# Query and key tiles of the last attention layer held as two fp32r tiles each, and a score tile made of three fp32r matmuls

**Trace summary.** How to read it: one execution, slowest core, us unless ns; L and a number is a source line. 1 busy time by engine, 2 the same in 40 slices (tenths; PEclk the granted TensorE clock), 3 DMA queues, 4 the chain that set the end, 5 groups by cost and what they waited for, 6 DMA issues and landing times. The chain is left out here.

```text
span 3806.9 us, 73749 instructions
## 1 busy us (share of the span) xinstructions
PE 3455.6 (91%) x22304; PEld 2606.0 (68%) x22304; DVE 2048.9 (54%) x5674; ACT 2183.3 (57%) x5133; POOL 1389.4 (36%) x1722
## 2 busy tenths in 40 slices
PE   7999999999999969999999968988888888888886
PEld 5766767667667658888888856666656565656664
DVE  3444545445455535555555545565656565656665
ACT  4555655555565534444444436666666666666665
POOL 2343333333333410111111114554545454545555
PEclk9999999999999989999999989999999999999999
DMA  2011111121111121111111121111111111111100
GB/s 94 20 65 38 37 38 37 38 73 37 38 37 37 34 98 58 58 61 54 59 58 66 50 88 42 37 37 38 37 38 37 38 37 38 37 38 37 37 18 26
DMA packets 103353, 175.74 MB, mean 46 GB/s; under 512 B 4288, under 2 KB 83392, under 8 KB 102976
## 3 DMA queue, kind: packets, MB, share of 16 engines
q1 hardware_dynamic: 102976, 171.21, 13.1%
HBM read 120.86 MB, written 37.75 MB: 42 GB/s over the span
## 5 line engine op out<-in xcount | busy, mean ns | idle before, releaser
L349 ACT ACTIVATE a_probs<-a_neg_s,a_neg_max 128x512 f32<-128x512 f32 x1280 | 914.4, 718 | 640.6 <-DVE a_neg_max L469 638.2
L469 DVE CUSTOM_DVE_ANT_0 a_neg_s<-a_sc,a_adj 128x512 f32<-128x512 f32 x1280 | 808.6, 687 | 270.4 <-PE a_sc L672 234.6
L263 POOL TENSOR_SCALAR a_probs<-a_probs,a_row_inv,a_row_keep 128x512 f32<-128x512 f32 x768 | 581.1, 769 | 737.6 <-DVE a_row_inv L482 737.5
L683 PE MATMUL a_tp<-a_ident,a_probs 128*128 128x128 f32 x5120 | 722.9, 282 | 118.2 <-ACT a_pt L358 97.6
L683 PEld LDWEIGHTS a_tp<-a_ident,a_probs 128*128 128x128 f32 x5120 | 578.9, 143 | 348.8 <-issue 140.1
L358 ACT ACTIVATE a_pt<-a_tp 128x512 f32<-128x512 f32 x960 | 563.0, 587 | 226.9 <-PE a_tp L683 226.8
L263 POOL TENSOR_SCALAR a_probs<-a_probs,a_row_inv 128x512 f32<-128x512 f32 x512 | 351.6, 701 | 788.2 <-DVE a_row_inv L482 788.1
L672 PE MATMUL a_sc<-a_k_t,a_q_t 32*128 32x512 f32 (+1 forms) x2560 | 484.1, 645 | 38.1 <-issue 37.5
L695 PE MATMUL a_rb<-a_pt,a_v 128*32 128x256 f32 (+1 forms) x5120 | 441.3, 387 | 15.7 <-ACT a_pt L358 14.5
L695 PEld LDWEIGHTS a_rb<-a_pt,a_v 128*32 128x32 f32 (+1 forms) x5120 | 230.0, 121 | 295.6 <-issue 190.6
L869 ACT ACTIVATE ff_tanh<-ff_ring,ff_b_half 128x512 f32<-128x512 f32 x192 | 132.2, 689 | 410.5 <-PE ff_ring L1014 410.5
(11 more groups left out here) (106 smaller groups left out, 5826.2 us busy)
## 6 DMA issues: line engine op xcount, KB each, us to landing
a_adj<-in_adj_dram SPq DMA_DIRECT2D x32, 1024.0 KB, 7.9
a_x_in<-in_x_dram SPq DMA_DIRECT2D x16, 768.0 KB, 6.2
a_y<-in_x_dram SPq DMA_DIRECT2D x16, 768.0 KB, 4.7
attended_dram<-a_y SPq DMA_DIRECT2D x16, 768.0 KB, 3.6
ff_a_in<-attended_dram SPq DMA_DIRECT2D x16, 768.0 KB, 4.4
ff_a_res<-ff_a_in SPq DMA_DIRECT2D x16, 768.0 KB, 3.5
ff_x_res<-in_x_dram SPq DMA_DIRECT2D x16, 768.0 KB, 4.5
layer_dram<-ff_y SPq DMA_DIRECT2D x16, 768.0 KB, 3.6
```

The costliest lines, as they stand in the source:

```text
L263: pool.tensor_scalar(out=place, in0=place, scalar1=row_inv[:, n % 2, k:k + 1], scalar2=row_keep[:, n % 2, k:k + 1] if L.guard else 1.0, op ...
L349: act.activation(probs[:, (4 * n + k) % PR], neg_s[:, (4 * n + k) % NR], ACT.Exp, scale=-1.0, bias=neg_max[:, n % 2, k:k + 1], accum_out=r ...
L469: dve.tensor_tensor_reduce(out=neg_s[:, (4 * n + k) % NR], in0=sc[:, k], in1=adj_sb[par][:, t], scale=-L.adj_factor, scalar=3.0e38, op0=AL ...
L683: last = pe.transpose(tp[:, k % 2, c * P:(c + 1) * P], probs[:, (4 * n + k) % PR, c * P:(c + 1) * P], ident[:])
```

**Old kernel.**

| what | value |
|---|---|
| median of 3 runs | 3809.87 us (3808.54 to 3812.22) |
| profiled execution: its time, its span | 3808.73 us, 3806.9 us |
| TensorE matmul busy, share of span | 3455.6 us, 91% |
| VectorE, ScalarE, GpSimd busy | 54%, 57%, 36% |
| mean granted TensorE clock | 0.966 |
| last layer, 2975 to 3350 us: TensorE, VectorE, ScalarE, GpSimd busy | 326.00, 220.82, 246.53, 190.90 us of 375 |
| last layer, 2600 to 3750 us: exponentials (L349), 48 in a batch | 584 |

**Computes.**

```python
q = (x @ Wq.T).reshape(b, n, 12, 32)
k = (x @ Wk.T).reshape(b, n, 12, 32)
v = (x @ Wv.T + bv).reshape(b, n, 12, 32)
scores = jnp.einsum('bqhd,bkhd->bhqk', q, k) * scale + (adj + adj)[:, None]
row_nonzero = jnp.any(scores != 0, axis=-1, keepdims=True)
scores = jnp.where(row_nonzero, scores, -jnp.inf)
p = jnp.nan_to_num(jax.nn.softmax(scores, axis=-1))
out = jnp.einsum('bhqk,bkhd->bqhd', p, v).reshape(b, n, h)
x = _layernorm(x + out @ Wo.T + bo)
```

**Patch.** In the last layer q_t and k_t become fp32r, and two new tiles q_l and k_l hold what the rounding left. ScalarE still copies each bank out; VectorE then subtracts that copy from the bank (one 128x512 operation for each of the six q and k tiles of a batch), and only after it is the bank free and the tile usable. A score tile is three fp32r matmuls into the same bank, the four row groups taken in turn within each term. The z tile, a product of q with a masked sum of keys of four columns, gets the same three terms, and GpSimd makes the two halves of the masked sums with three small operations in place of one.

```diff
-        q_t, k_t = sb("q_t", [P, NT, N]), sb("k_t", [P, NT, N])
+        split = L.guard
+        q_t, k_t = (sb(n, [P, NT, N], F32R if split else F32) for n in ("q_t", "k_t"))
+        q_l, k_l = (sb("q_l", [P, NT, N], F32R), sb("k_l", [P, NT, N], F32R)) if split else (None, None)
...
-                pool.tensor_scalar(out=k_sums[:, g], in0=head_mask[:], scalar1=k_sum[:, g:g + 1], scalar2=1.0,
-                                   op0=ALU.mult, op1=ALU.mult).then_inc(k_masked, 1)
+                pool.tensor_scalar(out=k_masked_f[:, g], in0=head_mask[:], scalar1=k_sum[:, g:g + 1], scalar2=1.0,
+                                   op0=ALU.mult, op1=ALU.mult).then_inc(k_sum_hi, 1)
+                pool.tensor_scalar(out=k_sums[:, g, 0], in0=head_mask[:], scalar1=k_sum[:, g:g + 1], scalar2=1.0,
+                                   op0=ALU.mult, op1=ALU.mult).then_inc(k_sum_hi, 1)
+                pool.wait_ge(k_sum_hi, b * (2 * NT) + (2 * g + 2))
+                pool.tensor_tensor(out=k_sums[:, g, 1], in0=k_masked_f[:, g], in1=k_sums[:, g, 0],
+                                   op=ALU.subtract).then_inc(k_masked, 1)
...
-                    act.activation(k_t[:, g], bank, ACT.Copy, accum_out=k_sum[:, g:g + 1]).then_inc(qk_done, 1)
+                    act.activation(k_t[:, g], bank, ACT.Copy, accum_out=k_sum[:, g:g + 1]).then_inc(qk_hi, 1)
                 else:
-                    act.activation(q_t[:, g], bank, ACT.Copy).then_inc(qk_done, 1)
+                    act.activation(q_t[:, g], bank, ACT.Copy).then_inc(qk_hi, 1)
...
+            def qk_tile(b, g, which, bank):
+                dve.wait_ge(qk_hi, b * (2 * NT) + (2 * g + which + 1))
+                dve.tensor_tensor(out=(k_l if which else q_l)[:, g], in0=bank, in1=(k_t if which else q_t)[:, g],
+                                  op=ALU.subtract).then_inc(qk_done, 1)
...
                 def filler(kind, b, n, s):
                     if kind == "x":
                         x_tile(b, n, bank((kind, n, s)))
+                    if kind in ("q", "k") and split:
+                        qk_tile(b, n, 1 if kind == "k" else 0, bank((kind, n, s)))
...
                 for t in range(QT):
-                    last = pe.matmul(bank[:, t * G:(t + 1) * G], q_t[:, g, t * P:(t + 1) * P], k_sums[:, g],
-                                     start=True, stop=True)
+                    toks = slice(t * P, (t + 1) * P)
+                    pe.matmul(bank[:, t * G:(t + 1) * G], q_t[:, g, toks], k_sums[:, g, 0], start=True, stop=False)
+                    pe.matmul(bank[:, t * G:(t + 1) * G], q_t[:, g, toks], k_sums[:, g, 1], start=False, stop=False)
+                    last = pe.matmul(bank[:, t * G:(t + 1) * G], q_l[:, g, toks], k_sums[:, g, 0], start=False, stop=True)
...
-                    for k in range(each * G, (each + 1) * G):
-                        _, t, j = L.at(n, k)
-                        rows = slice(j * RS, j * RS + dh)
-                        last = pe.matmul(sc[:, k], q_t[rows, g, t * P:(t + 1) * P], k_t[rows, g], start=True, stop=True)
+                    terms = [(q_t, k_t), (q_t, k_l), (q_l, k_t)] if split else [(q_t, k_t)]
+                    for term, (q_side, k_side) in enumerate(terms):
+                        for k in range(each * G, (each + 1) * G):
+                            _, t, j = L.at(n, k)
+                            rows = slice(j * RS, j * RS + dh)
+                            last = pe.matmul(sc[:, k], q_side[rows, g, t * P:(t + 1) * P], k_side[rows, g],
+                                             start=(term == 0), stop=(term == len(terms) - 1))
```

More of the change, by code:

```diff
@@ L110, in attention_layer @@
             row_keep, head_mask = sb("row_keep", [P, 2, 4]), sb("head_mask", [P, G])
-            k_sum, k_sums = sb("k_sum", [P, NT]), sb("k_sums", [P, NT, G])
+            k_sum, k_masked_f = sb("k_sum", [P, NT]), sb("k_masked_f", [P, NT, G])
+            k_sums = sb("k_sums", [P, NT, 2, G], F32R)
             adj_nsum, sum_nonzero = sb("adj_nsum", [P, QT]), sb("sum_nonzero", [P, NT, QT, G])
@@ L120, in attention_layer @@
         x_full, xt_hi, xt_lo = sem("x_full"), sem("xt_hi"), sem("xt_lo")
-        qk_full, qk_done, v_full, v_done = sem("qk_full"), sem("qk_done"), sem("v_full"), sem("v_done")
+        qk_full, qk_hi, qk_done, v_full, v_done = (sem(n) for n in ("qk_full", "qk_hi", "qk_done", "v_full", "v_done"))
+        k_sum_hi = sem("k_sum_hi")
         k_masked, z_full, z_done, adj_summed = sem("k_masked"), sem("z_full"), sem("z_done"), sem("adj_summed")
@@ L562, in _ @@
                 x_tile(0, d, rb[:, d % 2])
+            if split:
+                for g in range(NT - 1):
+                    for which in range(2):
+                        qk_tile(0, g, which, rb[:, early("k" if which else "q", g) % 2])
             dve.wait_ge(const_in, 16 * n_const)
```

**After the run.** New time over old: 1.013, so slower.

The changed kernel takes 3859.73 us (median of 4 runs, 3856.62 to 3860.4) against 3809.20 us for the kernel before (median of 4 runs). The ratio is 1.013 with a 95% interval of 1.0113 to 1.0148: it is 1.3% slower, 50.5 us. The profiled execution took 3860.4 us, its span 3858.6 us. The mean granted clock of TensorE is 0.957, from 0.966.

The account below looks back on a forecast made before the run. TensorE was taken to bound the last layer: 3810 - 71 (scores) + 19 (z) + 32 (subtractions' delays) = 3790 us, shaded to 3786 us since part of the delay falls into existing gaps; range 3750 to 3825 us.

Parts of the forecast that it names:

- the cost of the delays: VectorE's copy-then-subtract for six q and k tiles delays reciprocals, scaling and transposes: 2 us a batch, 32 us in all.
- the pace of TensorE: In the last layer TensorE, busy 326 of 375 us, sets the pace; shortening its work should mostly reach the end.
- The saving in the scores: Score tiles as three fp32r terms take 0.70 us, not 1.07 us: 0.37 us for each of 192 slots, 71 us.
- The overlap of the row groups: In the scores, the four row groups overlap in fp32r as in fp32, so three terms cost 3 x 0.23 = 0.70 us.
- The z tile: Twelve passes in place of eight take 1.2 us against 0.81 us: 0.4 us for each of 48 tiles, 19 us.
- The subtractions: On VectorE, ahead of the reciprocals, they delay reciprocals, scaling and the next slot's transposes, estimated at 32 us in all.
- The rival named for a slower kernel: Scores: 32-row fp32r matmuls don't overlap, 2.8 us a slot, near 4180 us; chance 0.20 for any slowdown over 0.2%.

**Why the prediction was wrong.**

The forecast was 3786 us, 24 us faster; the kernel took 3859.7 us, 50 us slower.

A batch of the last layer goes through twelve slots, each with four score tiles and one or two other pieces. The main cause is one wait and what followed it, in slot 10. There TensorE computes z1, the second tile of the row-sum guard, which needs sums over the k tile that was projected in slot 9. GpSimd makes these key sums after it has scaled the four probability tiles of slot 9. The change put VectorE's subtraction for k ahead of the reciprocals that this scaling needs (0.7 us) and made three operations of the sums in place of one (0.5 us). z1 started 4.95 us after the slot's scores in place of 3.74 us and took 0.46 us longer. Behind it TensorE's granted clock was 0.60, so that the transposes took 0.7 us and the v tile 1.0 us longer. Slot 10 grew from 7.45 to 10.66 us (means), 3.2 us in each of 15 batches, 48 of the 50.5 us. With the sums made ahead of the scaling and all else of the change left in, the kernel took 3809.5 us, the time of the kernel before.

The step that failed is the cost of the delays. The prediction put the subtractions and all that waits behind them at 32 us and let part of that fall into gaps; it gave nothing to GpSimd's longer key sums, to TensorE's wait for them, or to the clock behind that wait. The measured price of that path was 48 to 50 us. A second step failed with it, the pace of TensorE, and it kept the gain small.

Point by point:

- "TensorE sets the pace ... What shortens its work there should mostly reach the end." This step failed. TensorE was busy 326 of 375 us, but that is an average over twelve unlike slots. In slots 0, 2 and 8, which have no product with v behind the scores, the first transpose mostly waits for GpSimd's scaled tile and starts 1.47 to 1.54 us after the scores (medians), whether these take 1.07 or 0.90 us. In slots 6, 9 and 10 the piece behind the scores waits for ScalarE, 1.9 to 2.0 us after them in both kernels. With the key sums made early and the scores cut to one term, 0.44 us, 90 us of TensorE work were gone and the time fell by 28 us.
- The saving in the scores was put at 0.37 us a slot, 71 us. It measured 0.17 us (1.07 to 0.90 us), 33 us. The overlap of the row groups was right, 0.23 us for four matmuls of the middle term. The sum left out about 0.2 us for the start and end of a group, so this term was mis-sized. Of the 33 us some 12 us arrived, in the six slots with a product with v (0.78 us a batch).
- The z tile was put at 1.2 us, 0.4 us more, 19 us in all. It takes 1.34 us, 0.46 to 0.53 us more (0.111 us a matmul). That was nearly right in size, but not in its effect: in slot 3 the longer z cost nothing (7.97 us before, 7.82 us after, and 7.82 us again with z cut to its high halves), while in slot 10 the longer z together with the later start went with the fall of the clock. With a late start and a short z (the subtractions put alone into the kernel before, or z cut to its high halves in the changed one) slot 10 kept the clock in 12 and 11 of 13 batches; with the sums made first and the long z it kept it in 9 of 13; with both a late start and a long z, in none.
- The subtractions were seen to push back "the reciprocals, the scaling and the next slot's transposes", for 32 us. The mechanism was right: in slot 9's work GpSimd's scaling ends 0.7 us later. But alone in the kernel before they cost nothing over the whole (3807.3 us). Their effect was through the key sums, which the prediction didn't follow, although GpSimd's three operations stand in the diff.
- The clock was no term of the sum. The rival named for a slower kernel, no overlap of row groups, didn't occur; the kernel got slower by a way that the prediction didn't name.

What stays open: which of late start, long z and short scores the clock needs, since they were told apart only by how often it fell. Slot 4 grew by 0.3 us because the clock fell in it in 11 of 12 batches of the changed kernel in place of 6 of 12 (10.5 us where it stayed up, 11.6 to 12.1 us where it fell); what brings it down there wasn't tested. Slot 6, which computes the first guard tile z0, grew by 0.3 us as well; with the key sums made first it was back at 10.69 us, against 10.84 us before.

**What to carry to other kernels.**

When a change gives a tile one more producer step, follow everything that waits for that tile or stands behind the step in an in-order engine, down to the small operations; here three operations of 0.2 to 0.27 us behind 3.02 us of scaling decided the outcome, and moving them was worth 50 us. A busy share of 87% does not say that an engine sets the pace in each slot: compare the distance between two of its groups with the price of the first, and where there is a wait between them, a shorter group only lengthens the wait. A wait can cost nothing, too: in the kernel before, moving the key sums took away 0.78 us of waiting in slot 10, and the time stayed at 3807.6 us, because the next piece then waited for ScalarE. A stretch in which TensorE waits and then does little can cost more behind it than in it (here the z tile started 1.2 us later, and the pieces behind it took 1.7 us longer), so a wait near such work is to be priced at both clock levels.

**What the runs showed of the hardware.**

- Four 32-row fp32r matmuls of 512 columns on the four row groups cost 0.44 us alone and 0.23 us as a further term in the same banks; three terms cost 0.90 us, and the fp32 form 1.07 us.
- fp32r matmuls of four columns with 128x128 weights start 0.111 us apart at full clock and 0.21 us apart at half clock, against 0.10 us for a pass of fp32 at full clock.
- The granted clock behind slot 10's z tile depends on the combination. With scores of 0.90 us and a z tile of 1.34 us it was low in all 13 batches with a wait of 1.63 us for the key sums (the changed kernel), in 10 of 13 with a wait of 1.30 us and in 4 of 13 with none. With a z tile of 0.44 or 0.89 us it was low in 2 and 1 of 13 with a wait of 1.1 us, and in 1 of 13 in the kernel before with 0.78 us. With no wait, the long z and scores of 0.44 us it was low in 11 of 13.
